# Feed-forward weights prepared piece by piece during attention, turned by DMA, kept in DRAM

## The edit

Each of the three weights is cut into four chunks, and each chunk into four parts of 128x512. An event is one chunk: 24 events, one every 8 steps of attention from step 23 on, use the half of `VO` that is free after the start. The first 12 load a chunk, and ACT sums its absolute values. The last 12 load it again; ACT rounds it 5 steps after the first load, DVE clips it at 7, SyncE turns it with four DMA transposes at 8, and stores it to DRAM at 10. The turned weights come back in parts of 512 KB: w_down after the last event, in the last batch but one and into the same half of `VO`; w_gate and w_up from step 7 of the last batch, one part a step. The transposes on PE and their copies out of PSUM are gone, as is the work between the last head and the barrier. The loops over batches of PE, ACT, DVE and GpSimd are written out.

```diff
-    DOWN, UP, GATE = 2, 1, 0
-    ORDER = (DOWN, UP, GATE)
+    GATE, UP, DOWN = 0, 1, 2
...
+        spare = self.VO[:, 1, :]
+        self.chunk = spare[:, 0:2 * self.cw].bitcast(F32)
+        self.tern = spare[:, 2 * self.cw:3 * self.cw].bitcast(BF16)
+        self.turned = spare[:, 3 * self.cw:4 * self.cw].bitcast(BF16)
+        self.wT = [self.r["v"][:, 0, :].bitcast(BF16), self.r["v"][:, 1, :].bitcast(BF16), spare.bitcast(BF16)]
...
+        self.wT_dram = nc.dram_tensor("wT", (3, P, self.width), BF16, kind="Internal").ap()
...
+    def event(self, g, lag):
+        e, rest = divmod(g - lag - 23, 8)
+        return e if rest == 0 and 0 <= e < 6 * self.CHUNKS else None
...
+    def where(self, e):
+        return divmod(e % (3 * self.CHUNKS), self.CHUNKS)
...
+    def turned_part(self, j, q):
+        if j == self.DOWN:
+            return self.turned.rearrange("p (k n) -> p k n", n=P)[:, 4 * q:4 * q + 4, :]
+        return self.turned.rearrange("p (k n) -> p k n", k=4)[:, :, q * P:(q + 1) * P]
...
-            batch(0, 0)
-            with e.Fori(1, NB - 1, 2) as b:
-                batch(b, 1)
-                batch(b + 1, 0)
-            batch(NB - 1, 1)
+            for b in range(NB):
+                batch(b, b % 2)
...
+            def load_chunk(e, q):
+                if e == 0:
+                    sp.wait_ge(wo_lo, CHUNKS)
+                elif e <= 3 * sh.CHUNKS:
+                    sp.wait_ge(sh.abs_done, e)
+                else:
+                    sp.wait_ge(sh.low_done, e - 3 * sh.CHUNKS)
+                j, c = sh.where(e)
+                sp.dma_start(sh.chunk[:, q * sh.part:(q + 1) * sh.part], sh.source(j, c, q)).then_inc(sh.chunk_in, 16)
+            def turn_chunk(e):
+                done = e - 3 * sh.CHUNKS
+                j, _ = sh.where(e)
+                wait(sp, sh.kept, 16 * done)
+                sp.wait_ge(sh.tern_done, done + 1)
+                for q in range(4):
+                    sp.dma_start_transpose(sh.turned_part(j, q), sh.tern[:, q * sh.part:(q + 1) * sh.part]).then_inc(sh.turned_in, 16)
+            def keep_chunk(e):
+                sp.wait_ge(sh.turned_in, 64 * (e - 3 * sh.CHUNKS + 1))
+                sp.dma_start(*sh.kept_part(*sh.where(e))).then_inc(sh.kept, 16)
+            def load_back(j, q):
+                sp.wait_ge(sh.kept, 16 * 3 * sh.CHUNKS)
+                if j != sh.DOWN:
+                    sp.wait_ge(v_done, NV * NB)
+                at = slice(q * sh.cw, (q + 1) * sh.cw)
+                sp.dma_start(sh.wT[j][:, at], sh.wT_dram[j][:, at]).then_inc(sh.wT_in[j], 16)
+            def prepare(g):
+                for q in range(4):
+                    if sh.event(g, q) is not None:
+                        load_chunk(sh.event(g, q), q)
+                for lag, move in ((8, turn_chunk), (10, keep_chunk)):
+                    e = sh.event(g, lag)
+                    if e is not None and e >= 3 * sh.CHUNKS:
+                        move(e)
+                back = g - NH * (NB - 2) - 2
+                if 0 <= back < 4:
+                    load_back(sh.DOWN, back)
+                back = g - NH * (NB - 1) - FREE_AT - 1
+                if 0 <= back < 8:
+                    load_back(back // 4, back % 4)
...
+            def weight_total_ffn(j):
+                pool.wait_ge(sh.wpart_done, j + 1)
+                nc.gpsimd.partition_all_reduce(sh.wst[:, j, 1:2], sh.wst[:, j, 0:1], P, ALL_ADD).then_inc(sh.wtot_done, 1)
...
-            with pool.Fori(1, NB - 1) as b:
+            for b in range(1, NB - 1):
...
-            pool.wait_ge(v_done, NV * NB)
-            for m in range(3 * sh.CHUNKS):
-                j, c = sh.ORDER[m // sh.CHUNKS], m % sh.CHUNKS
-                if m >= sh.CHUNKS:
-                    pool.wait_ge(sh.abs_done, m - sh.CHUNKS + 1)
-                rows = sh.w_dram[j].shape[1] // sh.CHUNKS
-                nc.gpsimd.dma_start(sh.nat[0][:, c * sh.cw:(c + 1) * sh.cw].rearrange("p (t n) -> p t n", t=rows),
-                                    sh.w_dram[j][:, c * rows:(c + 1) * rows, :]).then_inc(sh.chunk_in[c], 16)
-            pool.wait_ge(qk_done, NALL)
-            for j in (sh.UP, sh.DOWN):
-                nc.gpsimd.dma_start(sh.nat[j].rearrange("p (t n) -> p t n", t=sh.w_dram[j].shape[1]), sh.w_dram[j]).then_inc(sh.nat_in[j], 16)
...
-            def sum_abs(m):
-                j, c = divmod(m, sh.CHUNKS)
-                act.wait_ge(sh.chunk_in[c], 16 * (j + 1))
-                wait(act, sh.abs_done, m)
-                nc.scalar.activation(xraw[:, :, :].rearrange("p t d -> p (t d)").bitcast(BF16), sh.nat[0][:, c * sh.cw:(c + 1) * sh.cw],
-                                     ACT.Abs, accum_out=sh.wabs[:, j, c:c + 1]).then_inc(sh.abs_done, 1)
+            def prepare(g):
+                e = sh.event(g, 5)
+                if e is None:
+                    return
+                j, c = sh.where(e)
+                act.wait_ge(sh.chunk_in, 64 * (e + 1))
+                if e < 3 * sh.CHUNKS:
+                    wait(act, sh.abs_done, e)
+                    nc.scalar.activation(sh.tern, sh.chunk, ACT.Abs, accum_out=sh.wabs[:, j, c:c + 1]).then_inc(sh.abs_done, 1)
+                else:
+                    act.wait_ge(sh.magic_done, 1)
+                    act.wait_ge(sh.winv_done, j + 1)
+                    nc.scalar.activation(sh.chunk, sh.chunk, ACT.Identity, bias=sh.magic[:, :], scale=sh.wst[:, j, 3:4]).then_inc(sh.round_done, 1)
...
-            def weight_round(j, c):
-                act.wait_ge(sh.winv_done, j + 1)
-                if sh.nat_in[j]:
-                    act.wait_ge(sh.nat_in[j], 16)
-                chunk = sh.nat[j][:, c * sh.cw:(c + 1) * sh.cw]
-                nc.scalar.activation(chunk, chunk, ACT.Identity, bias=sh.magic[:, :], scale=sh.wst[:, j, 3:4]).then_inc(sh.wround_done, 1)
...
+            def prepare(g):
+                e = sh.event(g, 7)
+                if e is not None and e >= 3 * sh.CHUNKS:
+                    done = e - 3 * sh.CHUNKS
+                    wait(dve, sh.turned_in, 64 * done)
+                    dve.wait_ge(sh.round_done, done + 1)
+                    nc.vector.tensor_scalar(sh.tern, sh.chunk, MAGIC, 1.0, ALU.subtract, ALU.min).then_inc(sh.low_done, 1)
+                    dve.wait_ge(sh.low_done, done + 1)
+                    nc.vector.tensor_scalar_max(sh.tern, sh.tern, -1.0).then_inc(sh.tern_done, 1)
+                for lag, part in ((6, weight_total_ffn), (10, weight_scale_ffn)):
+                    e = sh.event(g, lag)
+                    if e is not None and e < 3 * sh.CHUNKS and e % sh.CHUNKS == sh.CHUNKS - 1:
+                        part(e // sh.CHUNKS)
...
-            def weight_ternary(j):
-                if j == sh.GATE:
-                    dve.wait_ge(pv_done, NALL)
-                for c in range(sh.CHUNKS):
-                    at = slice(c * sh.cw, (c + 1) * sh.cw)
-                    dve.wait_ge(sh.wround_done, j * sh.CHUNKS + c + 1)
-                    done = nc.vector.tensor_scalar(sh.tern[j][:, at], sh.nat[j][:, at], MAGIC, 1.0, ALU.subtract, ALU.min)
-                done.then_inc(sh.wlow_done, 1)
-                dve.wait_ge(sh.wlow_done, j + 1)
-                nc.vector.tensor_scalar_max(sh.tern[j], sh.tern[j], -1.0).then_inc(sh.tern_done, 1)
...
-            weight_ternary(sh.GATE)
             for t in range(NT):
                 output_tile(NB - 1, t, 1)
-            weight_ternary(sh.UP)
-            weight_ternary(sh.DOWN)
...
-        wgT = sh.r["o"][:, 0, :].bitcast(BF16).rearrange("p (k n) -> p k n", k=KD)
-        wuT = sh.r["o"][:, 1, :].bitcast(BF16).rearrange("p (k n) -> p k n", k=KD)
-        wdT = sh.VO[:, 1, :].bitcast(BF16).rearrange("p (k n) -> p k n", k=KI)
+        wgT, wuT, wdT = (sh.wT[j].rearrange("p (k n) -> p k n", k=k) for j, k in ((sh.GATE, KD), (sh.UP, KD), (sh.DOWN, KI)))
...
-            pe.wait_ge(ident_done, 1)
-            for j in range(3):
-                t_view = sh.tern[j].rearrange("p (t n) -> p t n", t=NROW[j])
-                for g in range(GROUP):
-                    n = GROUP * j + g
-                    if n >= TURN_BANKS:
-                        last_in = n - TURN_BANKS
-                        pe.wait_ge(wturned_act if last_in % 2 else wturned_dve, last_in // 2 + 1)
-                    dst = ps[n % TURN_BANKS][:, :].bitcast(BF16)
-                    for a in range(4):
-                        for two in range(2):
-                            if j < 2:
-                                src, at = t_view[:, 2 * g + two, a * P:(a + 1) * P], a * 2 + two
-                            else:
-                                src, at = t_view[:, a, (2 * g + two) * P:(2 * g + two + 1) * P], two * 4 + a
-                            last = nc.tensor.transpose(dst[:, at * P:(at + 1) * P], src, ident[:, :])
-                    last.then_inc(wturned, 1)
...
-            pe.wait_ge(wturned_dve, 3 * GROUP // 2)
-            pe.wait_ge(wturned_act, 3 * GROUP // 2)
+            for j in range(3):
```

(130 more changed lines are left out.)

## The program it belongs to

```python
def weight_quant(w):
    s = 1.0 / jnp.clip(jnp.mean(jnp.abs(w)), 1e-5, None)
    return jnp.clip(jnp.round(w * s), -1.0, 1.0) / s
def bit_linear(x, w):
    return jnp.einsum('bsh,oh->bso', activation_quant(x), weight_quant(w))
def attn(x, c):
    q, k, v = split_heads(x @ Wq) / sqrt(128), split_heads(c @ Wk), split_heads(c @ Wv)
    a = softmax(jnp.einsum('bqhd,bkhd->bhqk', q, k))
    return merge_heads(jnp.einsum('bhqk,bkhd->bqhd', a, v)) @ Wo
def ffn(x):
    h = silu(bit_linear(x, w_gate)) * bit_linear(x, w_up)
    return bit_linear(rms_norm(h, ln_weight), w_down)
x = x + tanh(g_xattn) * attn(layernorm(x), ctx)
x = x + tanh(g_ffn) * ffn(layernorm(x))
```

## Where the time went without the edit

| What | Measured |
|---|---|
| median of three runs | 2273.51 us |
| the profiled execution, its span | 2272.28 us, 2270.2 us |
| PE, DVE, ACT, POOL busy in the span | 91%, 67%, 44%, 15% |
| stretch 264 to 1024 us: PE, DVE, ACT busy | 751.8, 518.1, 275.1 us of 760 |
| the same stretch: granted TensorE clock, DMA share | 1.00, 0.35 |
| stretch 1700 to 1780 us: PE busy, DMA share | 66.8 us of 80, 0.63 |
| stretch 1805 to 1825 us, in fives: PE busy, DMA share | 0 us, then 1.02, 1.06, 1.02, 1.15 |
| stretch 1835 to 1860 us: PE busy | 0 us |
| stretch 1900 to 2200 us: PE, DVE, ACT, POOL busy | 283, 247, 229, 222 us of 300 |
| ACT round of one chunk (128x2048), mean | 2.08 us |
| DVE clip to bf16 of one chunk, first pass, mean | 1.23 us |
| DVE second pass, 128x8192 bf16, mean | 2.29 us |
| transposes of `Ps` into `PT`, median to landing | 2.5 us |

### Its profile

The page is one execution under the profiler, slowest core; times in us unless marked ns, Lnnn a source line. Parts: engine busy times, 40 slices in busy tenths (PEclk is TensorE's granted clock), DMA queues, the critical chain, the costliest instruction groups (busy, mean ns, idle before and its releaser), DMA issues. The chain is left out here.

```text
span 2270.2 us, 40830 instructions
## 1 busy us (share of the span) xinstructions
PE 2056.9 (91%) x13984; PEld 1359.8 (60%) x14016; DVE 1531.3 (67%) x3905; ACT 1010.2 (44%) x2300; POOL 348.3 (15%) x404
## 2 busy tenths in 40 slices
PE   1389999999999999999999999999998728999997
PEld 0257777677767777776777677767775524333332
DVE  3577667666666666666667666666665557888884
ACT  4543333333333333333333333333333656777775
POOL 0000000000000000000000000000000106777774
PEclk9699999999999999999999999999999969999998
DMA  8332333333343333333333333333335932444443
GB/s 281 117 93 59 77 62 75 62 75 71 70 85 70 66 71 67 70 71 67 80 59 78 67 71 80 73 74 67 60 61 147 254 119 49 102 102 101 102 104 79
DMA packets 473160, 200.76 MB, mean 88 GB/s; under 512 B 433936, under 2 KB 433936, under 8 KB 471824
## 3 DMA queue, kind: packets, MB, share of 16 engines
q1 hardware_dynamic: 468656, 177.31, 35.5%
q0 software_dynamic: 4320, 20.97, 2.7%
HBM read 76.55 MB, written 16.78 MB: 41 GB/s over the span
## 5 line engine op out<-in xcount | busy, mean ns | idle before, releaser
L480 ACT ACTIVATE QK<-ps 128x512 f16<-128x512 f32 x256 | 152.8, 597 | 1010.5 <-PE ps L819 1010.5
L830 PE MATMUL ps<-w_v,xcT 128*128 128x512 f16 x1536 | 378.0, 384 | 70.1 <-DVE w_v L631 46.2
L819 PE MATMUL ps<-xcT,w_q 128*128 128x256 f16 x3072 | 378.9, 273 | 30.4 <-DVE w_q L631 20.0
L819 PE MATMUL ps<-xcT,w_k 128*128 128x256 f16 x3072 | 378.3, 273 | 0.0
L865 PE MATMUL ps<-w_o,OT 128*128 128x512 f16 x1536 | 376.7, 382 | 0.0
L819 PEld LDWEIGHTS ps<-xcT,w_q 128*128 128x128 f16 x3072 | 300.8, 98 | 122.1 <-DVE w_q L631 20.4
L819 PEld LDWEIGHTS ps<-xcT,w_k 128*128 128x128 f16 x3072 | 301.2, 98 | 35.4
L717 DVE SCALAR_TENSOR_TENSOR QK<-ps,QK 128x512 f16<-128x512 f32 x256 | 176.7, 690 | 202.7 <-ACT QK L480 202.7
L488 ACT ACTIVATE Pf<-ps,nb_,bscl 128x256 f32<-128x256 f32 x512 | 283.0, 560 | 41.4 <-DVE nb_ L697 41.4
L830 PEld LDWEIGHTS ps<-w_v,xcT 128*128 128x128 f16 x1536 | 149.9, 99 | 208.4 <-issue 67.7
L865 PEld LDWEIGHTS ps<-w_o,OT 128*128 128x128 f16 x1536 | 151.3, 99 | 181.0 <-issue 3.9
(11 more groups left out here) (127 smaller groups left out, 1926.6 us busy)
## 6 DMA issues: line engine op xcount, KB each, us to landing
xraw<-in_x_dram SPq DMA_DIRECT2D x16, 512.0 KB, 4.0
craw<-in_ctx_dram SPq DMA_DIRECT2D x16, 512.0 KB, 3.6
VO<-in_L_xattn_Wo_dram SPq DMA_DIRECT2D x8, 1024.0 KB, 6.4
resid<-in_x_dram SPq DMA_DIRECT2D x16, 512.0 KB, 4.0
PT<-Ps SPq DMA_TRANSPOSE x512, 2.5
x<-resid SPq DMA_DIRECT2D x16, 512.0 KB, 3.0
out_dram<-x1t SPq DMA_DIRECT2D x32, 256.0 KB, 2.4
x1t<-x SPq DMA_DIRECT2D x26, 256.0 KB, 2.8
```

Of the source, the lines that this page charges most:

```text
L819: done = nc.tensor.matmul(QKp[i % 2][:, side * S:(side + 1) * S], w[:, pw, kt, i * P:(i + 1) * P], xcT[:, par, side, pm, kt, :], start=(kt ...
L830: done = nc.tensor.matmul(bank[:, :], xcT[:, par, 1, pm, kt, t * P:(t + 1) * P], w_view["v"][:, pw, kt, group * 512:(group + 1) * 512], st ...
```

## On the chip

New time over old: 0.9647, so faster.

The kernel after takes 2195.94 us (median of four runs, 2194.96 to 2196.02), the kernel before 2273.18 us (median of four runs). The ratio is 0.9647, with a 95% interval of 0.9633 to 0.9662: 77 us less. The forecast was 2217 us, so the direction held, and the gain was 21 us larger than the 56 us that had been summed; the time lies at the lower edge of the stated range of 2195 to 2240 us. The profiled execution has a span of 2193.2 us, 77.0 less than the 2270.2 of before.

What follows compares the result with a forecast made beforehand. PE sets the time through the attention batches, busy 751.8 of 760 us. Terms 34 + 21 + 8 - 5 - 2 = 56 us, taken from 2273.5, give 2217 us, 8 times in 10 between 2195 and 2240.

Steps and rivals of the forecast that it cites:

- The last batch: Last attention batch: spreading the weight loads removes some 34 of PE's 38.8 us of waits for transposed probabilities; about 5 stay.
- The work between the last head and the barrier: Tail of attention: without rounding and clipping after PE's end, the barrier opens near 1840 us, 21 us earlier.
- The return of the batch loops: Attention batch loops: written-out code loses some 8 of the 10.4 us that PE waits on issue.
- The cost of the new work in attention: Attention batches: added DVE and ACT passes and 48 more transposes in the `PT` queue cost PE 5 us.
- The feed-forward start: After the x1 loads: load, statistics, rounding and transpose still last 20 us; removing PE's transposes gives little on top.
- The cold PE clock: Feed-forward start: a colder PE clock costs 2 us.
- The way in which the time could have risen to 2284 us: Attention: 24 events delay `PT` transposes, PE stalls 3 us each, 72 in all; chance of slower by over 0.3%: 0.05.

## Review

### Why the prediction was right in direction and 21 us short in size

The main cause of the gain is that the loads of the feed-forward weights no longer fill the DMA engines in the last attention batch. Before, PE waited 38.8 us for transposed probabilities (`PT`) there; after, 5.3. This stretch gave 36.5 of the 77 us. With those loads alone cut to 64 bytes a partition in the kernel before, and ScalarE's passes over the data kept, the wait fell to 4.3 us and the time from 2273.45 to 2239.24 us. On the Trainium skill's page "DMA: Bandwidth & Descriptors", section "Issuing engines are not separate DMA queues", it is stated that DMAs from different engines share the same 16 DMA engines and interleave. The trace agrees: GpSimd issued the loads and SyncE the transposes, and the transposes took 5.8 us to land instead of 2.6.

Term by term, in the order of the sum:

- **The last batch, forecast 34 us, measured 36.5.** The step held. The forecast left 5 us of waiting beside the new reloads of 512 KB a step, and 5.3 were measured, 33.5 less than before. The other 3.0 us are PE work that took 144.4 us instead of 147.4 in this stretch, as it ran slower after the long idle times: behind the longest wait, of 23.5 us, the granted clock was 0.50 (its level of 1.2 GHz) and six matmuls of 128x256 took 1.46 us instead of 0.83.
- **The work between the last head and the barrier, forecast 21, measured 21.7.** The step held. From PE's last matmul to the x1 loads it was 26.4 us and is 4.7. With rounding and clipping alone left out it is 5.0 us, and the kernel took 2256.51 us against 2273.45.
- **The return of the batch loops, forecast 8, measured 13.0.** The mechanism was right, the size off. It was sized as 8 of the 10.4 us that PE was recorded as waiting. With the loops alone written out the kernel took 2262.77 us against 2273.45, and the distance between batch marks shows 2.1 us lost per way back instead of the 1.7 that the waits show. The Trainium skill's page "Runtime: NRT & Kernel Launch", section "Instruction fetch mechanics", says that prefetch of instructions is sequential and that a taken branch outside the current window stops for a fetch. The trace agrees in that each way back costs 1.8 to 2.5 us and the same code written out nothing.
- **The cost of the new work in attention, forecast 5, measured 0.** A batch with the new events (one weight chunk each) takes 104.80 us in the kernel after, and 104.80 us in the kernel with only the loops written out, which has no events; over 13 batches both take 1362.38 us. 24 events, with 23 MB more of DMA traffic over the kernel and a DMA share of 0.43 to 0.48 instead of 0.35, fit entirely beside PE.
- **The feed-forward start, forecast 0, measured 9.7.** This is the step that failed. The forecast said that the chain of load, statistics, rounding and transpose behind the x1 loads stands alone and still lasts 20 us, so that it only moves, and that removing the transposes on PE gives little on top. It is 12.7 us of chain; the rest was a pause of over 7 us in which GpSimd stood still before a tensor_tensor of one column. In the kernel before, GpSimd's last work before the barrier was the three all-reduces for the weight means, and the change moved them far forward, ahead of other tensor_tensors. When one all-reduce was put back at the end of GpSimd's attention work in the kernel after, the stall of 7.5 us came back and the time rose from 2195.94 to 2201.73 us. With it the first gate matmul came 19.8 us after the x1 loads, against 12.7 without and 22.4 in the kernel before. The other 2.6 us (22.4 less 19.8) are the turning on PE and its copies, which ended just after the x tile was there. What the end of the pause alone would have given in the kernel before was not run: there PE's turning itself waited 5.1 us for DVE's copies, and DVE stood behind the paused chain.
- **The cold PE clock, forecast 2, measured 2.3.** From the first gate matmul to the end it is 388.9 us instead of 386.6: the first 62 matmuls take 16.69 us instead of 14.14, at a granted clock of 0.55 from 1805 to 1810 us, after PE had been idle for 17.45 us. With the transposes kept on PE (loops written out, loads cut, last rounding left out) 64 such matmuls took 14.35 us.
- The start of the kernel took 1.5 us more, which no step of the change explains; the traces of all kernels differ there, 272.0 to 277.1 us.

The way in which the time could have risen to 2284 us, transposes of an event holding up those of `PT` and 3 us of PE idle each time, did not happen: from 264 to 1648 us PE never waits for `PT`.

Together: 13.0 + 36.5 + 21.7 + 9.7 - 1.5 - 2.3 is 77 us. With the loops written out, the loads cut and the last rounding left out in one kernel it took 2206.79 us against 2273.03, 2.97% less, where the three edits one by one give 2.96% in sum, so these parts do not share time. The 21 us that were missing from the forecast are 9.7 at the feed-forward start, 5.0 for the loops, 5 for a cost that did not come, 2.5 in the last batch and 0.7 behind it, less 1.5 at the start of the kernel and 0.3 for the clock.

### What to carry to other kernels

Where one engine is busy for 99% of a long phase and the others have gaps, work from the seam behind it can move into that phase at no cost, if each piece is done before its next step needs it; here loads of 256 to 512 KB and passes of 2 us left the batch at 104.80 us. Before calling a chain at a seam fixed, look in it for idle time "on issue": it can belong to the order in which an engine was given its work, and then it goes away, or comes, with a change made elsewhere. A loop's cost is better read from the distance between equal marks of neighbouring passes than from the waits that the profile names.

### What the runs showed of the hardware that was not expected

- GpSimd can pause before a tensor_tensor when an all-reduce was the last such work that it ran. At the start of the feed-forward block the pause was 7.3 us after the input in the kernel before and 7.5 us with one all-reduce put back in the kernel after; it was 0.15 us where a tensor_tensor had run since the last all-reduce. A memset and the affine_select in between ran at once after the barrier and did not spare it. It does not show where GpSimd waits long for its input anyway: in the attention batches of the kernel before a tensor_tensor also follows an all-reduce, GpSimd waits some 46 us, and it starts within 0.3 us of its input. The Trainium skill's page "GPSIMD Engine Reference", section "2.1 Instruction dispatch", states that the first call to freshly loaded code pays a load of about 6 us that no instruction in the profile shows. The traces agree in kind, with 7.3 to 7.5 us and no instruction in the gap, and the pause comes more than once: at the start of the kernel before, three tensor_tensors right behind all-reduces wait 24.9 us on issue in total. That code is what is loaded there, no run shows.
- A way back of the loop over two batches costs 1.8 to 2.5 us, of which PE is recorded as waiting 1.7 on average.
